# Setup transfers of a graph network kernel reordered, and its node-row loop split into ten VectorE operations

### What is the reference?

```python
x, src, dst, edge_type_9, edge_weight = _rec_inputs()   # dst sorted
def gcn_conv(x, w, b, row, col, ew, n):
    h = x @ w
    deg = jax.ops.segment_sum(ew, col, num_segments=n)
    dinv = jnp.where(deg > 0, jax.lax.rsqrt(deg), 0.0)
    norm = dinv[row] * ew * dinv[col]
    return jax.ops.segment_sum(norm[:, None] * h[row], col, num_segments=n) + b
...
x = _layernorm(x + _L0_gnn_ref(...))   # gcn_conv three times
x = _layernorm(x + _L1_gnn_ref(...))
x = _layernorm(x + _L2_gnn_ref(...))
x = _layernorm(x + _L3_gnn_ref(...))
```

### What does the change do?

The five transfers of single words (`prev_i`, `next_i`) go from SyncE's queue to the head of ScalarE's, with a semaphore of their own. The load of x goes from the head of ScalarE's queue to behind the weights, and is waited for only in the second block, ahead of the loop. VectorE converts the targets when their three transfers are in, and reads the single words after the scan of the weights. ScalarE's two conversions wait for their own inputs only. In the node-row loop each of the five operations over 7 blocks becomes two, over 4 and 3 blocks.

```diff
--- before.py
+++ after.py
@@ -250,6 +250,7 @@
         tau_i = sb(edges_ctx, "tau_i", [P, NB], i32)
         qbase = sb(edges_ctx, "qbase", [QH, 2 * QT], i32)
         iota_items = sb(edges_ctx, "iota_items", [P, NI], i32)
+        s_x = sem(edges_ctx, "s_x")
         full = N_EDGES // EB - QH
         rest = N_EDGES - (QH + full) * EB
         inner = ExitStack()
@@ -282,6 +283,7 @@
         s_pad = sem(inner, "s_pad")
         s_set = sem(inner, "s_set")
         s_dst = sem(inner, "s_dst")
+        s_near = sem(inner, "s_near")
         s_ew = sem(inner, "s_ew")
         s_rest = sem(inner, "s_rest")
         s_wts = sem(inner, "s_wts")
@@ -357,15 +359,6 @@
                 sp.wait_ge(s_pad, 1)
                 for part, a in edge_rows(ins["dst"]):
                     sp.dma_start(part(dst_i), a).then_inc(s_dst, 16)
-                sp.wait_ge(s_pad, 4)
-                last = ins["dst"][0:(2 * QH - 1) * EB].rearrange("(q e) -> q e", e=EB)
-                with nc.allow_non_contiguous_dma(reason="one index per batch"):
-
-                    sp.dma_start(prev_i[1:QH, 0:1], last[0:QH - 1, EB - 1:EB]).then_inc(s_dst, 16)
-                    sp.dma_start(prev_i[0:QH, 1:2], last[QH - 1:2 * QH - 1, EB - 1:EB]).then_inc(s_dst, 16)
-                    sp.dma_start(next_i[0:QH, 0:1], last[1:QH + 1, 0:1]).then_inc(s_dst, 16)
-                    sp.dma_start(next_i[0:QH - 2, 1:2], last[QH + 1:2 * QH - 1, 0:1]).then_inc(s_dst, 16)
-                    sp.dma_start(next_i[QH - 2:QH - 1, 1:2], ins["dst"][(2 * QH - 1) * EB:(2 * QH - 1) * EB + 1][None, :]).then_inc(s_dst, 16)
                 sp.wait_ge(s_pad, 5)
                 for part, a in edge_rows(ins["edge_weight"]):
                     sp.dma_start(part(ew_f), a).then_inc(s_ew, 16)
@@ -391,10 +384,15 @@
             @block.scalar
             def _(act):
 
-                act.wait_ge(s_dst, 16 * 8)
-                act.wait_ge(s_pad, 2)
-                act.dma_start(X[:, 0:NB - 1, :], ins["x"][0:(NB - 1) * P, :].rearrange("(h l) d -> l h d", l=P)).then_inc(s_rest, 16)
-                act.dma_start(X[0:N_NODES - (NB - 1) * P, NB - 1, :], ins["x"][(NB - 1) * P:N_NODES, :]).then_inc(s_rest, 16)
+                act.wait_ge(s_pad, 4)
+                last = ins["dst"][0:(2 * QH - 1) * EB].rearrange("(q e) -> q e", e=EB)
+                with nc.allow_non_contiguous_dma(reason="one index per batch"):
+
+                    act.dma_start(prev_i[1:QH, 0:1], last[0:QH - 1, EB - 1:EB]).then_inc(s_near, 16)
+                    act.dma_start(prev_i[0:QH, 1:2], last[QH - 1:2 * QH - 1, EB - 1:EB]).then_inc(s_near, 16)
+                    act.dma_start(next_i[0:QH, 0:1], last[1:QH + 1, 0:1]).then_inc(s_near, 16)
+                    act.dma_start(next_i[0:QH - 2, 1:2], last[QH + 1:2 * QH - 1, 0:1]).then_inc(s_near, 16)
+                    act.dma_start(next_i[QH - 2:QH - 1, 1:2], ins["dst"][(2 * QH - 1) * EB:(2 * QH - 1) * EB + 1][None, :]).then_inc(s_near, 16)
                 act.wait_ge(s_pad, 7)
                 for t, name in ((src_i, "src"), (typ_i, "edge_type_9")):
                     for part, a in edge_rows(ins[name]):
@@ -402,8 +400,9 @@
                 act.wait_ge(s_set, len(zeroed_weights) + len(unit_rows))
                 for a, b in loads(w2_raw):
                     act.dma_start(a, b).then_inc(s_wts, 16)
-                act.wait_ge(s_rest, 16 * 8)
-                act.wait_ge(s_wts, 16 * len(loads(w2_raw)))
+                act.dma_start(X[:, 0:NB - 1, :], ins["x"][0:(NB - 1) * P, :].rearrange("(h l) d -> l h d", l=P)).then_inc(s_x, 16)
+                act.dma_start(X[0:N_NODES - (NB - 1) * P, NB - 1, :], ins["x"][(NB - 1) * P:N_NODES, :]).then_inc(s_x, 16)
+                act.wait_ge(s_rest, 16 * 6)
                 nc.scalar.copy(src_f[:], src_i[:])
                 nc.scalar.copy(typ_f[:], typ_i[:])
 
@@ -448,10 +447,7 @@
                 link(V.memset(far[0:1, 1:P], 99999.0))
                 link(V.memset(far[0:1, P:2 * P], 0.0))
                 link(V.memset(far[0:1, 0:1], -1.0))
-                dve.wait_ge(s_dst, 16 * 8)
-                link(V.tensor_copy(next_f[:], next_i[:]))
-
-                link(V.tensor_copy(prev_f[:], prev_i[:]))
+                dve.wait_ge(s_dst, 16 * 3)
                 V.tensor_copy(dst_f[:], dst_i[:]).then_inc(s_dstwin, 1)
                 dve.wait_ge(s_dstwin, 1)
 
@@ -473,6 +469,9 @@
                 link(V.tensor_tensor_scan(running_w[:].rearrange("q h e -> q (h e)"), same[:].rearrange("q h e -> q (h e)"),
                                           ew_f[:].rearrange("q h e -> q (h e)"), 0.0, ALU.mult, ALU.add))
 
+                dve.wait_ge(s_near, 16 * 5)
+                link(V.tensor_copy(next_f[:], next_i[:]))
+                link(V.tensor_copy(prev_f[:], prev_i[:]))
                 link(TT(link_q[:], dst_f[:, :, 0], prev_f[:], ALU.is_equal))
                 link(TT(chain_q[:], dst_f[:, :, 0], dst_f[:, :, EB - 1], ALU.is_equal))
                 link(TT(chain_q[:], chain_q[:], link_q[:], ALU.mult))
@@ -645,6 +644,8 @@
                 for h, j0 in HJ:
                     evict(view4(per_half(carry_on[:]), h, j0), QH)
 
+                act.wait_ge(s_x, 32)
+
                 def step(g, i, k, first):
                     if not first:
                         act.wait_ge(x_turned, g - 1)
@@ -717,15 +718,21 @@
 
                 def step(g, i, k, first):
                     dve.wait_ge(w_got[k], (i + 1) * (16 * GROUP))
-                    nodes = node_f[:, bass.ds(g * GROUP, GROUP)][:, :, None].to_broadcast([P, GROUP, P])
-                    TT(cmp[:], window[:, k, :, 0:P], nodes, ALU.is_equal).then_inc(w_chain, 1)
-                    dve.wait_ge(w_chain, g * 3 + 1)
-
-                    TT(window[:, k, :, P:2 * P], cmp[:], window[:, k, :, P:2 * P], ALU.mult).then_inc(w_chain, 1)
-                    TT(window[:, k, :, 0:P], window[:, k, :, 0:P], nodes, ALU.is_le).then_inc(w_chain, 1)
-                    dve.wait_ge(w_chain, g * 3 + 3)
-                    V.reduce_sum(upto[:, bass.ds(g * GROUP, GROUP)], window[:, k, :, 0:P], AX.X)
-                    V.reduce_sum(deg[:, bass.ds(g * GROUP, GROUP)], window[:, k, :, P:2 * P], AX.X).then_inc(w_taken, 1)
+                    parts = (0, 4), (4, GROUP)
+                    for a, z in parts:
+                        nodes = node_f[:, bass.ds(g * GROUP + a, z - a)][:, :, None].to_broadcast([P, z - a, P])
+                        TT(cmp[:, a:z, :], window[:, k, a:z, 0:P], nodes, ALU.is_equal).then_inc(w_chain, 1)
+                    for n, (a, z) in enumerate(parts):
+                        nodes = node_f[:, bass.ds(g * GROUP + a, z - a)][:, :, None].to_broadcast([P, z - a, P])
+                        dve.wait_ge(w_chain, g * 6 + n + 1)
+
+                        TT(window[:, k, a:z, P:2 * P], cmp[:, a:z, :], window[:, k, a:z, P:2 * P], ALU.mult).then_inc(w_chain, 1)
+                        TT(window[:, k, a:z, 0:P], window[:, k, a:z, 0:P], nodes, ALU.is_le).then_inc(w_chain, 1)
+                    for n, (a, z) in enumerate(parts):
+                        dve.wait_ge(w_chain, g * 6 + 2 * n + 4)
+                        V.reduce_sum(upto[:, bass.ds(g * GROUP + a, z - a)], window[:, k, a:z, 0:P], AX.X)
+                        last = V.reduce_sum(deg[:, bass.ds(g * GROUP + a, z - a)], window[:, k, a:z, P:2 * P], AX.X)
+                    last.then_inc(w_taken, 1)
                     dve.wait_ge(w_taken, g + 1)
                 skewed(dve, [(0, step)])
```

### Where does the old version spend its time?

The page is one execution under the profiler, slowest core; times in us unless marked ns, Lnnn a source line. Parts: engine busy times, 40 slices in busy tenths (PEclk is TensorE's granted clock), DMA queues, the critical chain, the costliest instruction groups (busy, mean ns, idle before and its releaser), DMA issues. The chain is left out here.

```text
span 11780.9 us, 173449 instructions
## 1 busy us (share of the span) xinstructions
PE 6818.5 (58%) x34416; PEld 5375.2 (46%) x34417; DVE 5216.2 (44%) x18756; ACT 1868.7 (16%) x7436; POOL 8054.5 (68%) x8347
## 2 busy tenths in 40 slices
PE   3455555577787874555556444444445666565656
PEld 3455555455555554555555444444432222233533
DVE  4333333377777752222223322222243333336979
ACT  2111211111111111111112100000010000001223
POOL 4777777677777747777775677777757777774055
PEclk7555555577777765555555666666656665665578
DMA  2111111100000000000000111111123333335920
GB/s 74 32 33 32 32 33 32 28 7 7 7 7 7 7 10 13 13 13 13 13 13 15 25 26 26 26 26 26 24 50 104 105 104 104 105 104 187 327 79 14
DMA packets 565238, 560.84 MB, mean 48 GB/s; under 512 B 253271, under 2 KB 331931, under 8 KB 565170
## 3 DMA queue, kind: packets, MB, share of 16 engines
q1 hardware_dynamic: 294220, 379.83, 9.7%
q0 software_dynamic: 264416, 174.74, 9.5%
q10 hardware_dynamic: 6534, 5.48, 0.2%
HBM read 332.24 MB, written 227.19 MB: 47 GB/s over the span
## 5 line engine op out<-in xcount | busy, mean ns | idle before, releaser
L906 POOL DMA_INDIRECT p4msg<-table,p4idx x1568 | 1504.1, 959 | 630.8 <-issue 477.5
L906 POOL DMA_INDIRECT p3msg<-table,p3idx x1568 | 1491.1, 951 | 596.1 <-issue 477.5
L906 POOL DMA_INDIRECT p2msg<-table16b,p2idx x1568 | 1502.6, 958 | 486.0 <-issue 477.6
L906 POOL DMA_INDIRECT p1msg<-table,p1idx x1568 | 1489.3, 950 | 505.2 <-issue 477.3
L1618 POOL DMA_INDIRECT e_msg<-table_q,e_idx x1568 | 1490.1, 950 | 488.8 <-issue 477.5
L1007 PE MATMUL p3acc<-p3msg,p3hot 128*128 x4736 | 1050.3, 402 | 943.3 <-ACT p3msg L928 943.3
L1007 PE MATMUL p1acc<-p1msg,p1hot 128*128 x4736 | 1047.6, 389 | 947.4 <-ACT p1msg L928 806.5
L1007 PE MATMUL p4acc<-p4msg,p4hot 128*128 x4736 | 938.7, 385 | 1066.9 <-ACT p4msg L931 1066.3
L1007 PEld LDWEIGHTS p1acc<-p1msg,p1hot 128*128 128x128 f32 x4736 | 1024.8, 331 | 970.7 <-issue 970.7
L1007 PEld LDWEIGHTS p3acc<-p3msg,p3hot 128*128 128x128 f32 x4736 | 1024.9, 331 | 968.7 <-issue 968.7
L1007 PEld LDWEIGHTS p4acc<-p4msg,p4hot 128*128 128x128 f32 x4736 | 893.6, 293 | 1111.9 <-issue 1111.9
(11 more groups left out here) (452 smaller groups left out, 10516.6 us busy)
## 6 DMA issues: line engine op xcount, KB each, us to landing
node_at_edge<-p1zeros SPq DMA_DIRECT2D x196, 256.0 KB
at_edge<-node_at_edge SPq DMA_DIRECT2D x196, 256.0 KB, 3.1
messages<-hid SPq DMA_DIRECT2D x196, 256.0 KB, 2.3
segment_matrices<-e_seg SPq DMA_DIRECT2D x196, 256.0 KB, 2.1
f_hid<-messages SPq DMA_DIRECT2D x196, 256.0 KB, 4.2
f_seg<-segment_matrices SPq DMA_DIRECT2D x196, 256.0 KB, 4.0
prefix<-f_sum SPq DMA_DIRECT2D x196, 256.0 KB, 3.9
p1msg<-table,p1idx POOLq DMA_INDIRECT x1568
```

Of the source, the lines that this page charges most:

```text
L906: nc.gpsimd.indirect_dma_start(msg[:, k, u, 0:gathered], None, table, bass.IndirectOffsetOnAxis(idx[:, k, u:u + 1], 0)).then_inc(gathered_ ...
```

### How long did it take before?

| what | value |
|---|---|
| median of 3 runs | 11789.97 us |
| lowest, highest | 11783.3, 11793.39 us |
| profiled execution, its own time | 11782.61 us |
| profiled execution, span | 11780.9 us |
| last setup work of ScalarE ends | 104.07 us |
| first work of the second block | 104.88 us |
| first, last group of the node-row loop starts on VectorE | 140.5, 279.3 us |

### Faster or slower?

Run time stayed within half a per cent, down by 0.17%.

| what | before | after |
|---|---|---|
| median of 16 runs | 11788.42 us | 11768.35 us |
| lowest, highest | 11783.3, 11793.39 us | 11757.67, 11775.82 us |
| ratio, 95% interval | | 0.9983, 0.9975 to 0.999 |
| profiled execution, span | 11780.9 us | 11767.0 us |
| last setup work of ScalarE ends | 104.07 us | 97.31 us |

The kernel became 20.1 us faster. The trace divides that: the second block starts 6.7 us earlier, the work from there to the loop takes 0.3 us less (35.3 in place of 35.6), and the loop takes 134.5 us in place of 144.2, 9.7 us less. Together that is 16.7 us by the end of the loop. The rest of the program is the same code and took 11,499.1 us in this profile against 11,496.2 before. Runs of one kernel are spread over 10 to 18 us, so neither the 3 us between 16.7 and 20.1 nor those 3 us of the rest can be told from scatter.

What follows compares the result with a forecast made beforehand. The prediction took ScalarE to bound the setup and GpSimd's gathers the loop; about 21 us from the setup and 5 from the loop make 26 us, giving 11,764 us, between 11,744 and 11,783.

Steps and rivals of the forecast that it cites:

- 21 us from the setup: Setup up to ScalarE's end at 104.1 us: 7 us from an earlier queue, 6 from unawaited weights, 5 to 10 from x.
- 5 us from the loop: Node-row loop: shorter VectorE operations release GpSimd's gathers sooner, 0.2 to 0.7 us in each of 12 groups.
- the band within 0.2%: Whole kernel: a time changed by at most 0.2%, chance 0.45, against 0.52 for faster and 0.03 for slower.
- the rule that a gather ends 0.82 us after the operation it met: Loop, GpSimd: a gather started during a tensor-tensor operation ends 0.82 us after it, taking 1.64 us in place of 0.95.
- more gathers might meet an operation: Loop: ten operations may meet gathers more often, limiting the gain to 0.2 to 0.7 us a group.
- VectorE's longer total work fits into the period: Loop: VectorE's own longer work, some 6.3 us a group, fits into the 11 us period that GpSimd sets.
- The setup step that failed: Setup queues: ScalarE starts 20 us earlier, less 13 for single words, leaving 7; SyncE's window writes start some 7 us earlier.
- The five transfers of single words cost about 13 us wherever they stand.: Head of ScalarE's queue: all five taken as 13 us, since the second issue alone had held SyncE for 10.2 us.
- ScalarE's queue starts 20 us earlier.: Setup: ScalarE's queue starts at about 3.2 us, where it had waited for the single words until 23.5 us.
- x takes 20 to 25 us in place of 31.: ScalarE's queue: behind window writes and edge weights, x takes 20 to 25 us in place of 30.8, gaining 5 to 10.
- The wait for the weights to land goes away.: ScalarE's conversions: they no longer wait from the end of the issues near 93.3 until 99.1 us, gaining 6 us.
- SyncE's window writes start earlier, lose x as company, and end sooner than ScalarE.: SyncE's queue in the setup: window writes start some 7 us earlier, without x beside them, and end before ScalarE.

### Why was the prediction partly right?

The forecast was 11,764 us within 11,744 to 11,783, as a sum of 21 us from the setup and 5 us from the loop. The kernel went from 11788.42 to 11768.35 us, ratio 0.9983 (0.9975 to 0.999). The total holds, but by luck, through two misses that cancelled in part: the setup gave 6.7 us and the loop 9.7. A gain of 0.17% also falls in the band within 0.2%, to which I had given 0.45, and not in the one beyond it, at 0.52.

**The main cause of the gain is the loop**, in which GpSimd gathers rows from DRAM while VectorE compares, multiplies and sums those of the group before. A gather that starts while VectorE works on two inputs in SBUF ends 0.82 us after that operation, and not 0.95 us after its own start. Shorter operations release it earlier. The loop went from 144.2 to 134.5 us. With the ten operations alone, in the old setup, it took 134.3 us (whole kernel: ratio 0.999, 0.998 to 0.9999). With only the six two-input operations split it took 134.2, and with only the reductions split 144.3.

This mechanism was forecast, and so was the rule that a gather ends 0.82 us after the operation it met. The size of the term was off: the forecast had 0.2 to 0.7 us in each of 12 groups, about 5 us, because more gathers might meet an operation. As many met one as before, two of seven. Their delay fell from 1.6 us a group (0.69 and 0.88 over the usual 0.95) to 0.7, that is 0.9 us a group, and the 11 middle steps from group to group shortened by just that, from 11.0 to 10.1 us on the mean; the first two steps kept their length. That VectorE's longer total work fits into the period was right: it still waited 4.7 to 4.8 us for rows in each of them. The page "SBUF — State Buffer" of the Trainium skill, section "Who interferes with whom", says that "A DVE instruction with two SBUF inputs contends with a GpSimd instruction that reads SBUF", and that a reduction never does. The traces agree, with gathers that read their row numbers from a tile in SBUF: 1.24 and 1.37 us beside the two-input operations of the changed kernel against 0.94 beside a reduction.

**The setup step that failed** was the one on the queues. The forecast had no term for the edge arrays' transfers, as if their length did not depend on the order, and had SyncE's window writes start some 7 us earlier. In the kernel before, the sources and edge types held ScalarE's queue for 5.9 and 12.0 us. With the new order the two arrays held ScalarE's queue for 17.8 and 32.5 us, the targets came at 28.3 us in place of 23.5 at most, the edge weights at 61.1 in place of 50.0, and SyncE began to write the targets' windows at 36.3 in place of 29.9 and those of the running sums at 78.9 in place of 67.4. In long stretches the DMA engines moved 26 GB/s at a share of 0.06, as much as one of sixteen engines makes: the second part of each array is 97 rows, 15 us at that rate, and with all four arrays under way together they took 60 us. What shows it: loaded as 96 rows and 1 row, with nothing else touched, the setup of the changed kernel ended 51.5 us earlier (46.65 in place of 98.15) and the kernel took 11717.97 us; the same split in the kernel before ended its setup 55.5 us earlier. The page "DMA: Bandwidth & Descriptors" of the Trainium skill, section "Why a DMA increments its semaphore by 16 and not by 1", says that a transfer uses the largest number of engines up to 16 that divides the slowest dimension of both its source and its target. By that rule 97, a prime, gets 1 engine and 96 gets 16; both traces agree, 26 GB/s before the split and 263 after it.

The other steps of the setup, one by one:

- *The five transfers of single words cost about 13 us wherever they stand.* Wrong: at the head of ScalarE's queue all five were issued in 2.4 us (3.25 to 5.65). The 10.2 us read from SyncE was the queue waiting behind the targets' 97 rows. With those split and the words left in their old place, the same issue took 0.55 us.
- *ScalarE's queue starts 20 us earlier.* Right: 3.25 in place of 23.53 us. But its first array had to wait until 9.65 us for its tile to be cleared, 4.0 us that the forecast did not have.
- *x takes 20 to 25 us in place of 31.* Right in direction, too small a gain: 17.5 us.
- *The wait for the weights to land goes away.* Right: the conversions began at 92.33 us, 0.04 us after the last issue; before, they waited 5.8 us.
- *SyncE's window writes start earlier, lose x as company, and end sooner than ScalarE.* They started later, ran beside x (its issue lasts from 74.8 to 92.3 us, theirs from 78.9 to 90.5), and ended sooner by 1 us only. This is the other half of the failed step: in the kernel before they had landed at 97.5 us, and in the changed one at 96.3, so whatever ScalarE's queue saved beyond some 7 us could not show. With x issued behind the conversions ScalarE's part ended 4.5 us earlier, and the second block began 0.5 us earlier, held by the window writes that stood behind the late edge weights.

On ScalarE's queue the account is: 20.3 us earlier start, 2.4 us for the words and 4.0 us of waiting for a cleared tile, 32.4 us more for the two arrays, 5.8 us less for the weights' issues (14.3 in place of 20.1), 13.8 less for x and its issue (17.9 in place of 31.7), 5.8 less for the landing. That leaves 6.9 us, the 6.8 us by which its work ended sooner. So the savings on this queue came to more than the forecast, and 32.4 us of longer arrays took them back. They are no gain that the tails merely hid: several of them are the tails seen from another place, and with the 97 rows split in both kernels the new order was worth 2.8 us (46.65 against 49.43 us).

### What carries over to other kernels?

Before reordering transfers, look at the DMA share in fine stretches of the slow stage. A flat 0.06 at 26 GB/s under a full queue was one engine's worth here, and the row count of a transfer mattered more than its place: one row split off each of four transfers was worth 50 us, the new order 7. A long issue tells about what stands ahead of it in the queue and not about the transfer it names, so don't carry its length along when you move it. Where GpSimd sets a loop's pace with gathers beside VectorE, split VectorE's two-input operations, and leave one-input reductions whole.

### What was not expected of the hardware?

- Four loads on two queues, each with a part of 97 rows, got no more than one DMA engine's rate between them: it stayed at 26 GB/s while both SyncE's and ScalarE's queue had work waiting. A second queue brought no second engine.
- The delay of a gather has a fixed tail. It ended 0.81 to 0.82 us after the operation it had met, whether that was 0.69 or 1.09 us long, so the loss depends on how much of the operation is left when the gather starts. The operation that follows does not hold it: in the kernel before, a gather that started at 169.52 us ended at 171.16, 0.82 us after the end of the first operation, with the next one running from 170.38 to 171.47.
- The new order, worth 6.7 us with the tails, was worth only 2.8 us without them (46.65 against 49.43 us).
